# Last 96 gate and up rows of each expert repacked into fewer products, with one pass over 32 rows for both halves

## The chip, the cores and the metric

One core of a Trainium2 chip. The time is that of one execution in device microseconds (us); three runs of the kernel before gave 885.67, 889.65 and 894.78 us, median 889.65.

## The reference

The block computes, in float32, a state-space kernel from the inputs (h, 4096 tokens of 256 numbers), adds a layernorm and an attention of 16 heads, and then a mixture of experts:

```python
def _mlp(h, wg, wu, wd):
    return jax.nn.silu(h @ wg) * (h @ wu) @ wd      # 256 -> 352 -> 256
probs = softmax(x_tokens @ router_w + router_b)     # 16 experts, the best 2 per token
expert_inputs = zeros((16, 640, 256)).at[idx_flat, pos_c].add(x_pair)
expert_outputs = vmap(_mlp)(expert_inputs, w_gate, w_up, w_down)
return x + _mlp(x, sw_gate, sw_up, sw_down) + gathered.reshape(N, 2, d).sum(axis=1)
```

Only the 16 routed experts change. Each takes 640 rows (its capacity), has 352 hidden numbers, and gate and up matrices of 256 x 352.

## The kernel before

Three stages follow each other: `make_tokens` (the state-space kernel), `attend` (attention and routing), and `experts`. This change is in `experts` and in `ExpertWeights`, which holds the weights.

**Products in three parts.** Each float32 factor is split into a high part (rounded to the type of TensorE's fast products) and a low part (the rest). A product is then three: high by high, weight-low by high, high by row-low (`PARTS`). ScalarE makes the high part by a copy, VectorE the low part by a subtraction. Weights are split so too: `gate_up_high` and `gate_up_low` for one expert's gate and up matrices in one instruction each (128 partitions x 1408), `down_high` and `down_low` for its down matrix in two each.

**Units.** `UNITS` is a list of 25 units of work: 4 blocks of the shared MLP, the 16 experts, 5 more shared blocks. Each engine walks through this list in an order that is written out by hand; semaphores alone tie the engines together. TensorE runs `gate_up(i)` and then `down(i - 1)`, so that the down products of one unit lie behind the gate and up products of the next.

**Steps of an expert.** `gate_up` has six steps for an expert: two halves of 320 rows (`COLS`), and three blocks of hidden numbers (`FT`: 128, 128 and 96 wide). A step is 6 products for gate into one PSUM bank and 6 for up into another (two blocks of the depth of 256, three parts each), 72 products in an expert. There are two banks of either kind, used in turn (`q % 2`), so a step may only begin when VectorE has finished the step before the last (`hf_ready`). Between the steps stand the turns (transposes) of the rows of the next expert: 8 after the fourth step, 2 after the sixth. `down` makes 45 products of 256 columns into two banks in turn (`DB`); its third pair needs that the first has been copied out (`yb_ready`).

**The elementwise work of a step.** ScalarE: silu of the gate bank into `sg` (line 1974). VectorE: up bank times `sg` into `hf` (line 2068). ScalarE: high part of `hf` into `hid` (line 1927, `hid_high`). VectorE: low part (line 2011, `hid_low`). Between these stand, in each engine's own order, the split of the next expert's weights after step 2 (lines 1937 and 2017), the split of the down weights after step 3 (1943 and 2022), and the high and low parts of the next expert's rows (`x_high` line 1915, `x_low` line 1999) around steps 5 and 6.

**Rows in and out.** GpSimd fetches the 640 rows of an expert from DRAM with five indirect DMAs (line 2132), and adds its 640 output rows into DRAM with five others (`send`, line 2141). ScalarE scales the output rows out of PSUM into `yb` (`rows_out`, line 1955); that comes last in a unit, behind `hid_high` and `x_high`. The queue of SyncE loads each expert's weights with four DMAs (`ExpertWeights.load`).

Elsewhere in the kernel the scores of the attention are products on 48 or 50 of the array's 128 rows, two side by side (lines 1214 and 1218), its values are products with 32 columns of weights at four places side by side (line 1234), and line 1257 turns a tile into 16 partitions.

Of the kernel before, what the change touches and what calls it, by code (L numbers as in the profile page):

```python
# [551 lines left out]
def attend(nc, h_dram, weights, ident, bank_all, psum, h_tok, y_t, y_dram, wide_r, raw, router, shared_w):  # L552
# [43 lines left out]
    with ExitStack() as ctx:  # L596
# [268 lines left out]
        def _(act):  # L865
# [55 lines left out]
            for c in LOOPS:  # L921
                a, d, t, u = c + 3, c + 1, c - 1, c - 2
                for i in range(NP):
# [44 lines left out]
                    for k in {(C - 1, 7): (0,), (C, 1): (1, 2)}.get((c, i), ()):  # L968
                        act.wait_ge(sw_loaded, 64)
                        whole, high, low = shared_w.pieces(0, *shared_w.shared())[k]  # L970
                        A_(high, whole, ACT.Copy).then_inc(sw_high, 1)
# [5 lines left out]
        def _(dve):  # L977
# [74 lines left out]
            def shared_low(k):  # L1052
                dve.wait_ge(sw_high, k + 1)
                whole, high, low_ = shared_w.pieces(0, *shared_w.shared())[k]
                TT(low_, whole, high.bitcast(F32), ALU.subtract)
# [604 lines left out]
class ExpertWeights:  # L1660
# [3 lines left out]
    def __init__(self, sb, W):  # L1664
        self.w_gate, self.w_up, self.w_down, self.sw_gate, self.sw_up, self.sw_down = W
        E, D, F = self.w_gate.shape
        self.E, self.DT, self.FT, self.F, self.D = E, D // P, -(-F // P), F, D
        self.rest = F - (self.FT - 1) * P
        self.gu_cols = self.DT * 2 * F
# [8 lines left out]
    def region(self, k):  # L1678

        at, mid = 2 * self.cols * k, 2 * self.cols * k + 2 * self.gu_cols  # L1680
        return (self.split[:, at:mid].rearrange("p (l t g f) -> p l t g f", l=2, t=self.DT, g=2),
                self.split[:, mid:at + 2 * self.cols].rearrange("p (l t d) -> p l t d", l=2, t=self.FT))
# [15 lines left out]
    def load(self, sp, n, b, done):  # L1698

        wg, wu, wd = ((self.sw_gate, self.sw_up, self.sw_down) if n == self.E else  # L1700
                      (self.w_gate[n], self.w_up[n], self.w_down[n]))
        gu, dn = self.views(b)
        full = (self.FT - 1) * P
        for k, w in ((0, wg), (1, wu)):
            sp.dma_start(gu[:, :, k], w.rearrange("(t p) f -> p t f", p=P)).then_inc(done, 16)
        sp.dma_start(dn[:, 0:self.FT - 1], wd[0:full].rearrange("(t p) d -> p t d", p=P)).then_inc(done, 16)
        sp.dma_start(dn[0:self.rest, self.FT - 1], wd[full:]).then_inc(done, 16)

    def pieces(self, b, gu, dn):

        rgu, rdn = self.views(b)
# [5 lines left out]
def experts(nc, weights, router, ident, psum, h_tok, y_t, y_dram, sum_dram, out):  # L1717
# [38 lines left out]
    K = [FT * len(c) for c in COLS]  # L1756
    R = [(t + 1) // 2 for t in NT]
    NX = [XB if is_expert(i) else int(i > 0) for i in range(NU)]

# [8 lines left out]
    with ExitStack() as ctx:  # L1768
# [18 lines left out]
        hh_ready, hl_ready = sem("hh_ready"), sem("hl_ready")  # L1787
        d_ps, yb_ready, h_done = sem("d_ps"), sem("yb_ready"), sem("h_done")
# [22 lines left out]
        def split_of(i):  # L1811
# [5 lines left out]
                          for v in free for k in range(v.shape[1] // (4 * n))]  # L1817
        sums_bank, list_bank = psum[XB0][:, 0:router.NT * E], psum[XB0 + 1][:, 0:router.NSLOT]
# [4 lines left out]
        def _(pe):  # L1823
# [11 lines left out]
            def gate_up(i):  # L1835
# [7 lines left out]
                for j in range(K[i]):  # L1843
                    c0, cw = COLS[i][j // FT]
                    f = j % FT
                    q = GU[i] + j
                    need(pe, hf_ready, q - 1)
                    for g, bank in ((0, GB), (1, UB)):
                        m = 0
                        for dt in range(DT):  # L1850
                            for l, r in PARTS:
                                last = mm(psum[bank + q % 2][0:FW[f], 0:cw], gu[:, l, dt, g, f * P:f * P + FW[f]],  # L1852
                                          x_view(i, r)[:, dt, c0:c0 + cw], start=(m == 0), stop=(m == 3 * DT - 1))
                                m += 1
# [53 lines left out]
        def _(act):  # L1908
# [11 lines left out]
            def hid_high(i, j):  # L1920
                c0, cw = COLS[i][j // FT]
                f = j % FT
                q = GU[i] + j
                act.wait_ge(hf_ready, q + 1)
                if j == 0 and i >= 2:
                    act.wait_ge(d_ps, DN[i - 1])
                A_(hid[0:FW[f], i % 2, 0, f, c0:c0 + cw], hf[0:FW[f], q % 2, 0:cw], ACT.Copy).then_inc(hh_ready, 1)  # L1927

            def gate_up_high(n):
                i = unit_of(n)  # L1930
                act.wait_ge(w_in[n % 2], 64 * (n // 2 + 1))
                if n == 0:
                    act.wait_ge(router.list_ps, T // router.QT)
                if n >= 2:
                    act.wait_ge(gu_ps, GU[i - 1])
                whole, high, _ = weights.pieces((n + 1) % 2, *weights.expert(n))[0]
                A_(high, whole, ACT.Copy).then_inc(gw_hi, 1)

            def down_high(n):
                if n >= 2:  # L1940
                    act.wait_ge(d_ps, DN[unit_of(n) - 1])
                for whole, high, _ in weights.pieces((n + 1) % 2, *weights.expert(n))[1:]:
                    A_(high, whole, ACT.Copy).then_inc(dw_hi, 1)

            def rows_out(i):
                n = UNITS[i][1]
                for j in range(R[i]):
# [13 lines left out]
            for i in range(NU + 1):  # L1961
                if i < NU:
                    for j in range(K[i]):
                        f = j % FT
                        cw = COLS[i][j // FT][1]
# [8 lines left out]
                        A_(sg[0:FW[f], q % 2, 0:cw], psum[GB + q % 2][0:FW[f], 0:cw], ACT.Silu).then_inc(sg_ready, 1)  # L1974
# [9 lines left out]
                        if i == LAST + 1 and j == 0:  # L1984
                            rows_out(LAST)
                    hid_high(i, K[i] - 1)
                    if is_expert(i + 1):
                        for j in range(0 if K[i] == 3 else 2, XB):
                            x_high(i + 1, j)
                if i and is_expert(i - 1) and i - 1 != LAST:  # L1990
                    rows_out(i - 1)

        @block.vector
        def _(dve):
# [11 lines left out]
            def hid_low(i, j):  # L2006
                c0, cw = COLS[i][j // FT]
                f = j % FT
# [5 lines left out]
            def gate_up_low(n):  # L2014
                dve.wait_ge(gw_hi, n + 1)
                whole, high, low = weights.pieces((n + 1) % 2, *weights.expert(n))[0]
                TT(low, whole, high.bitcast(F32), ALU.subtract).then_inc(gw_lo, 1)

            def down_low(n):
                for k, (whole, high, low) in enumerate(weights.pieces((n + 1) % 2, *weights.expert(n))[1:]):  # L2020
# [36 lines left out]
            for i in range(NU + 1):  # L2057
                if i < NU:
                    for j in range(K[i]):
                        f = j % FT  # L2060
                        cw = COLS[i][j // FT][1]
                        q = GU[i] + j
                        if j == 4 and is_expert(i + 1):
                            x_low(i + 1, 0)
                            x_low(i + 1, 1)
                        dve.wait_ge(sg_ready, q + 1)
                        need(dve, hl_ready, q - 1)
                        TT(hf[0:FW[f], q % 2, 0:cw], psum[UB + q % 2][0:FW[f], 0:cw], sg[0:FW[f], q % 2, 0:cw],  # L2068
                           ALU.mult).then_inc(hf_ready, 1)
# [40 lines left out]
                    if is_expert(i + 1):  # L2110
                        for j in range(0 if K[i] == 3 else 2, XB):
# [73 lines left out]
def vision_tower_block(nc, x, log_dt, inv_A_real, A_imag, B_ri, W_qkv, b_qkv, W_out, b_out, router_w, router_b,  # L2185
# [13 lines left out]
    with ExitStack() as ctx:  # L2199
# [19 lines left out]
        experts(nc, weights, router, ident, psum, h_tok, y_t, y_dram, sum_dram, out)  # L2219
# [27 lines left out]
```

## Time and profile before

| | |
|---|---|
| median of three runs | 889.65 us |
| the profiled execution, time and span | 895.94 us, 894.0 us |
| TensorE (PE) busy | 813.9 us, 91% of the span |
| VectorE (DVE), ScalarE (ACT), GpSimd (POOL) busy | 615.5, 484.8 and 510.0 us |
| experts, from the first to the last one's first product | about 559 to 812 us of the span |
| one expert to the next | 17.0 us |

PEld is the load of weights into TensorE, which runs beside the products. PEclk is the share of TensorE's clock that was granted. A busy time of TensorE does not say that it works at its best rate, since matmuls overlap; starts are exact, ends are modelled.

### The profile page before, as it was taken

How to read it: one execution, taken by the hardware profiler on the slowest of the kernel's cores; microseconds unless marked ns; L12 is line 12 of the kernel's file. 1: busy time of each engine (PE TensorE's matmuls, PEld its weight loads, DVE VectorE, ACT ScalarE, POOL GpSimd, SP SyncE). 2: the span in 40 equal slices, each digit the busy share in tenths (PEclk: the TensorE clock that was granted, in tenths of full speed). 3: DMA queues.
4: the chain of work that ended last, by engine and by line, in shares of the span. 5: the costliest groups of instructions: out<-in, count | busy, mean ns of one | idle time of the engine just before them, and what ended most of it. 6: DMA issues, size and time to landing. Idle time of an engine off the chain costs nothing. (4 is left out here: it accounts for less than half of the span.)

```text
span 894.0 us, 19695 instructions
## 1 busy us (share of the span) xinstructions
PE 813.9 (91%) x7249; PEld 695.8 (78%) x7249; DVE 615.5 (69%) x1345; ACT 484.8 (54%) x1080; POOL 510.0 (57%) x657
## 2 busy tenths in 40 slices
PE   3265699999999999999999999999999999999998
PEld 3265576677777677777566778999999999999887
DVE  6999357688889989988662786764565565464276
ACT  5555222667776666666554233565665665665432
POOL 1999223435444547764454794477777777774700
PEclk9567699899999999999796999999999999999999
DMA  9333389776866565555302311366676667662582
GB/s 308 106 67 73 102 124 99 125 95 96 155 99 95 84 88 85 86 85 86 50 16 61 98 26 44 102 145 146 126 144 163 126 131 177 121 126 31 59 283 95
DMA packets 107526, 96.71 MB, mean 108 GB/s; under 512 B 30024, under 2 KB 104616, under 8 KB 107432
## 3 DMA queue, kind: packets, MB, share of 16 engines
q1 hardware_dynamic: 90584, 73.66, 39.3%
q0 software_dynamic: 15360, 21.15, 14.7%
q8 instruction: 59, 0.97, 0.5%
q10 hardware_dynamic: 1488, 0.66, 0.4%
q14 instruction: 35, 0.29, 0.1%
HBM read 40.99 MB, written 28.65 MB: 78 GB/s over the span
## 5 line engine op out<-in xcount | busy, mean ns | idle before, releaser
L1852 PE MATMUL bank<-xt,split 128*128 128x320 f32 (+4 forms) x1440 | 236.6, 321 | 1.0 <-issue 0.7
L1852 PEld LDWEIGHTS bank<-xt,split 128*128 128x128 f32 (+1 forms) x1440 | 214.9, 179 | 12.3 <-issue 1.8
L1026 DVE TENSOR_REDUCE mx<-bank 128x2 f32<-128x512 f32 x256 | 164.5, 685 | 43.6 <-PE bank L1214 43.2
L956 ACT ACTIVATE pr<-bank 128x512 f32<-128x512 f32 x256 | 139.7, 598 | 46.3 <-PE bank L1218 45.2
L2068 DVE TENSOR_TENSOR hf<-bank,sg 128x320 f32<-128x320 f32 (+5 forms) x123 | 63.6, 517 | 139.4 <-ACT sg L1974 137.3
L2141 POOL DMA_INDIRECT sum_scratch<-yb,sum_row x75 | 119.1, 1588 | 50.1 <-ACT yb L1955 32.1
L1974 ACT ACTIVATE sg<-bank 128x320 f32<-128x320 f32 (+5 forms) x123 | 56.7, 461 | 126.2 <-PE bank L1852 123.2
L1886 PE MATMUL bank<-split,hid 128*128 128x256 f32 (+1 forms) x1008 | 124.9, 282 | 0.0
L1886 PEld LDWEIGHTS bank<-split,hid 128*128 128x128 f32 (+1 forms) x1008 | 121.2, 189 | 0.5
L2132 POOL DMA_INDIRECT xg<-y_scratch,sum_row x80 | 85.5, 1069 | 44.5 <-issue 19.8
L1214 PE MATMUL bank<-split 48*128 48x256 f32 x512 | 101.3, 313 | 10.0 <-DVE mx L1026 5.7
L1218 PE MATMUL bank<-split 50*128 50x256 f32 x512 | 103.7, 318 | 0.5 <-ACT pr L956 0.3
L1214 PEld LDWEIGHTS bank<-split 48*128 48x128 f32 x512 | 71.2, 189 | 39.0 <-issue 19.3
L445 PE MATMUL bank<-w_pow,g_all 64*64 64x64 f32 x1024 | 39.5, 343 | 41.3 <-DVEq L352 37.8
L1218 PEld LDWEIGHTS bank<-split 50*128 50x128 f32 x512 | 72.7, 193 | 4.1 <-ACT pr L956 3.1
L790 POOL TENSOR_TENSOR vare<-mv,eps 128x2 f32<-128x2 f32 x32 | 6.2, 195 | 121.2 <-DVE mv L993 121.2
L1234 PE MATMUL bank<-pr,va 128*32 128x256 f32 x1024 | 74.2, 411 | 0.1
L445 PEld LDWEIGHTS bank<-w_pow,g_all 64*64 64x64 f32 x1024 | 38.4, 247 | 42.4 <-ACT w_pow L222 22.1
L1927 ACT ACTIVATE hid<-hf 128x320 fp32r<-128x320 f32 (+5 forms) x123 | 60.0, 488 | 12.1 <-DVE hf L2068 12.1
L2011 DVE TENSOR_TENSOR hid<-hf,hid 128x320 fp32r<-128x320 f32 (+5 forms) x123 | 63.6, 517 | 2.9 <-ACT hid L1927 0.3
L1179 PE MATMUL bank<-xt,wqk 128*128 128x256 f32 x360 | 50.9, 292 | 1.7 <-DVE raw L1016 1.1
L1179 PEld LDWEIGHTS bank<-xt,wqk 128*128 128x128 f32 x360 | 45.3, 192 | 5.7 <-issue 2.9
(228 smaller groups left out, 1380.6 us busy)
## 6 DMA issues: line engine op xcount, KB each, us to landing
split<-raw SPq DMA_DIRECT2D x189, 128.0 KB, 4.8
raw<-in_L_ffn_w_gate_dram SPq DMA_DIRECT2D x16, 352.0 KB, 3.8
raw<-in_L_ffn_w_up_dram SPq DMA_DIRECT2D x16, 352.0 KB, 4.4
sum_scratch<-zero SPq DMA_DIRECT2D x1, 4736.0 KB, 17.5
y_scratch<-y SPq DMA_DIRECT2D x16, 256.0 KB, 3.0
raw<-in_L_ffn_w_down_dram SPq DMA_DIRECT2D x16, 256.0 KB, 4.8
h_scratch<-h_out SPq DMA_DIRECT2D x30, 128.0 KB, 2.8
out_dram<-h_tok SPq DMA_DIRECT2D x7, 512.0 KB, 3.3
```

Source lines behind the costliest of these rows:

```text
L445: last = nc.tensor.matmul(psum[2 * b + s][64 * j:64 * j + 64, q * LB:(q + 1) * LB], g_all[h, r, :, :, g * GP + 2 * q + j].rearrange("p c a ...
L956: A_(pr[:, 2 * (i % 4) + k].rearrange("p t s -> p (t s)"), psum[S2B + k], ACT.Exp, scale=SCALE).then_inc(p_ready, 1)
L1026: nc.vector.tensor_reduce(mx[:, :, 2 * j + k], psum[S1B + k].rearrange("p (t s) -> p t s", t=QT), AX.X, ALU.max).then_inc(s1_max, 1)
L1179: last = mm(out, l, r, start=(k == 0), stop=(k == len(pairs) - 1))
L1214: last1 = mm(psum[S1B + k][:, q * S:(q + 1) * S], qs(n1)[r, h1 + k, q * P:(q + 1) * P], ks(n1)[r, h1 + k], start=True, stop=True)
L1218: last2 = mm(psum[S2B + k][:, q * S:(q + 1) * S], ks(c)[r, h2 + k, q * P:(q + 1) * P], qs(c)[r, h2 + k], start=True, stop=True)
L1234: last = mm(psum[POB][32 * j:32 * j + 32, (g % 2) * S:(g % 2 + 1) * S], va[:, n % NV, kt, 17 * h:17 * h + 32], pr[:, h % 8, kt], start=(kt ...
L1852: last = mm(psum[bank + q % 2][0:FW[f], 0:cw], gu[:, l, dt, g, f * P:f * P + FW[f]], x_view(i, r)[:, dt, c0:c0 + cw], start=(m == 0), stop ...
L1886: last = mm(psum[DB + q % 2][:, (s % 2) * D:(s % 2 + 1) * D], hid[0:FW[f], i % 2, l, f, s * P:(s + 1) * P], dn[0:FW[f], r, f], start=(m == ...
L2011: TT(hid[0:FW[f], i % 2, 1, f, c0:c0 + cw], hf[0:FW[f], q % 2, 0:cw], hid[0:FW[f], i % 2, 0, f, c0:c0 + cw].bitcast(F32), ALU.subtract).th ...
L2132: G.indirect_dma_start(xg[:, n % 2, s], None, y_dram, bass.IndirectOffsetOnAxis(ap=sum_row[:, NS * n + s:NS * n + s + 1], axis=0)).then_in ...
L2141: G.indirect_dma_start(sum_dram, bass.IndirectOffsetOnAxis(ap=sum_row[:, NS * n + s:NS * n + s + 1], axis=0), out_rows(n, s), None, comput ...
```

## The change

For the experts alone, the last 96 columns of gate and of up are stored in another order, and the last block of hidden numbers is computed in another way.

- **Order of steps.** The two full blocks of both halves come first (four steps), then the last block of either half (two steps).
- **The first product group of a last step** takes 128 columns of weights: the last 64 gate columns and the last 64 up columns side by side, in three parts, 6 products. Gate comes out on partitions 0 to 63 of the gate bank, up on 64 to 127.
- **The second group** takes the remaining 32 gate and 32 up columns, high and low parts side by side (128 columns of weights), 4 products in all: two of the full width with the rows' high part, and between them two with 64 columns of weights (the high parts alone) and the rows' low part. So the sum of high by high and high by low is on partitions 0 to 63 of the up bank, and weight-low by high on 64 to 127. An expert has 4 x 12 + 2 x 10 = 68 products.
- **Elementwise.** ScalarE copies partitions 64 to 127 of the up bank into `sg` in both last steps. After the second one VectorE adds both halves (64 partitions x 640), ScalarE takes the silu of 32 partitions x 640, VectorE the product of 32 x 640. Only then are both last steps told as finished (`hf_ready` by 2). The silu and the product of the wide group are for 64 partitions.
- **Order on ScalarE and VectorE.** `x_high` and `x_low` of the third piece stand between the pieces of this chain; the first copy of `rows_out` of the expert before stands ahead of the last two `hid_high`.
- **Weights.** The split of gate and up is three instructions for one on each engine (1024, 256 and 128 columns), and the last rows of the down matrix are loaded by two DMAs for one.

```diff
+        cut = self.F - self.tail                       # ExpertWeights.load
+        sp.dma_start(dn[0:self.tail, self.FT - 1], wd[cut:]).then_inc(done, 16)
+        sp.dma_start(dn[self.tail:self.rest, self.FT - 1], wd[full:cut]).then_inc(done, 16)
...
+    STEPS = [[(c, f) for c in cols for f in range(FT - 1)] + [(c, FT - 1) for c in cols] for cols in COLS]
+    H, FULL = weights.tail, F - weights.rest
+    HALVES = 2
...
+                    else:                              # gate_up, the last block
+                        main, narrow = gu
+                        for m, (dt, l, r) in enumerate(parts):
+                            mm(gate[:, 0:cw], main[:, l, dt, 2 * FULL:], x[r][:, dt], start=(m == 0),
+                               stop=(m == len(parts) - 1))
+                        mm(up[:, 0:cw], narrow[:, 0], x[0][:, 0], start=True, stop=False)
                         for dt in range(DT):
+                            mm(up[0:H, 0:cw], narrow[:, dt, 0:H], x[1][:, dt], start=False, stop=False)
+                        for dt in range(1, DT):
+                            last = mm(up[:, 0:cw], narrow[:, dt], x[0][:, dt], start=False, stop=(dt == DT - 1))
...
-                whole, high, _ = weights.pieces((n + 1) % 2, *weights.expert(n))[0]
-                A_(high, whole, ACT.Copy).then_inc(gw_hi, 1)
+                for whole, high, _ in weights.expert_pieces(n)[:weights.GU]:
+                    last = A_(high, whole, ACT.Copy)
+                last.then_inc(gw_hi, 1)
...
+                        if packed:                     # ScalarE
+                            A_(sg[H:, q % 2, 0:cw], psum[UB + q % 2][H:, 0:cw], ACT.Copy).then_inc(tail_low, 1)
+                        A_(sg[0:rows, q % 2, 0:cw], psum[GB + q % 2][0:rows, 0:cw], ACT.Silu).then_inc(sg_ready, 1)
+                        if packed and j == K[i] - 1:
+                            if is_expert(i + 1):
+                                for k in range(2, XB):
+                                    x_high(i + 1, k)
+                            act.wait_ge(tail_sums, UNITS[i][1] + 1)
+                            A_(narrow_gate, narrow_gate, ACT.Silu).then_inc(tail_gate, 1)
+                            if is_expert(i - 1):
+                                rows_out(i - 1, range(1))
                         if j:
                             hid_high(i, j - 1)
...
-                if i and is_expert(i - 1) and i - 1 != LAST:
-                    rows_out(i - 1)
+                if is_expert(i) and is_expert(i - 1):
+                    rows_out(i - 1, range(1, R[i - 1]))
...
+                        if packed and j == K[i] - 1:   # VectorE
+                            dve.wait_ge(tail_low, HALVES * (UNITS[i][1] + 1))
+                            TT(narrow_sum, narrow_ups, narrow_sum, ALU.add).then_inc(tail_sums, 1)
                         dve.wait_ge(sg_ready, q + 1)
...
+                        else:
+                            TT(hf[0:H, q % 2, 0:cw], psum[GB + q % 2][H:, 0:cw], sg[0:H, q % 2, 0:cw], ALU.mult)
+                        if packed and j == K[i] - 1:
+                            if is_expert(i + 1):
+                                for k in range(2, XB):
+                                    x_low(i + 1, k)
+                            dve.wait_ge(tail_gate, UNITS[i][1] + 1)
+                            TT(hf[H:FW[f], :, 0:cw], narrow_up, narrow_gate, ALU.mult).then_inc(hf_ready, HALVES)
```

## Rows read from the trace of the kernel before

**Rows 1.** The page's first part: engine, busy us (share of the span) and instructions.
```profile
PE 813.9 (91%) x7249; PEld 695.8 (78%) x7249; DVE 615.5 (69%) x1345; ACT 484.8 (54%) x1080; POOL 510.0 (57%) x657
```
**Rows 2.** Busy time by window: PE, PEld, DVE, ACT, POOL, granted clock, DMA share, GB/s.
```profile
640.00:660.00 20.00, 20.00 (x153) 19.98 (x152) 9.64 (x21) 11.68 (x26) 15.49 (x12) 1.00 0.64 129
```
**Rows 3.** Chain of waits, 600 to 680 us, one expert: start, us, engine and line.
```profile
641.84 7.04 PE bank L1852 x48
648.88 0.87 PE bank L1831 x8
649.76 3.53 PE bank L1852 x24
653.28 0.22 PE bank L1831 x2
653.50 5.33 PE bank L1886 x45
658.84 7.04 PE bank L1852 x48
```
**Rows 4.** Chain of waits from 820 us to the end, its shares.
```profile
by line: PE bank L1852 54.6%; PE bank L1886 40.1%; issue 0.9%; DVE h_tok L2122 0.9%
```
**Rows 5.** Timeline of PE, 306 to 309 us: start, us, line, out<-in.
```profile
306.33 0.28 PE L1214 MATMUL bank<-split 48*128 48x256 f32 x1
...
306.45 0.28 PE L1214 MATMUL bank<-split 48*128 48x256 f32 x1
...
306.66 1.68 PE L1179 MATMUL bank<-wv,xt 128*128 128x256 f32 x12
308.27 0.38 PE L1214 MATMUL bank<-split 48*128 48x256 f32 x1
...
308.50 0.28 PE L1214 MATMUL bank<-split 48*128 48x256 f32 x1
```
**Rows 6.** Timeline of PE, 192 to 195 us.
```profile
192.47 1.70 PE L1179 MATMUL bank<-wo,ot 128*128 128x256 f32 x12
194.00 0.38 PE L1257 MATMUL bank<-ident,ms 128*16 128x128 f32 x2
194.31 0.38 PE L1214 MATMUL bank<-split 48*128 48x256 f32 x1
```
**Rows 7.** Timeline of PE, 298 to 301 us.
```profile
298.65 1.07 PE L1234 MATMUL bank<-pr,va 128*32 128x256 f32 x16
299.65 0.39 PE L1257 MATMUL bank<-ident,ms 128*16 128x128 f32 x2
299.87 0.60 PE L1263 MATMUL bank<-ident,o_sb 128*128 128x128 f32 x4
```
**Rows 8.** Timeline of all engines in one expert, 640 to 660 us.
```profile
643.97 1.37 ACT L1937 ACTIVATE split<-raw 128x1408 fp32r<-128x1408 f32 x1
...
645.40 0.44 ACT L1974 ACTIVATE sg<-bank 128x320 f32<-128x320 f32 x1
...
646.28 1.62 DVE L2017 TENSOR_TENSOR split<-raw,split 128x1408 fp32r<-128x1408 f32 x1
...
648.47 0.49 DVE L2068 TENSOR_TENSOR hf<-bank,sg 96x320 f32<-96x320 f32 x1
...
649.51 3.77 PE L1852 MATMUL bank<-xt,split 128*128 128x320 f32 x24
...
650.21 0.48 DVE L2068 TENSOR_TENSOR hf<-bank,sg 128x320 f32<-128x320 f32 x1
...
655.22 0.41 DVE L1999 TENSOR_TENSOR xt<-bank,xt 128x256 fp32r<-128x256 f32 x1
655.68 0.84 ACT L1955 ACTIVATE yb<-bank,best 128x256 f32<-128x256 f32 x2 [0.63 <-PE bank L1886]
657.29 1.62 POOL L2141 DMA_INDIRECT sum_scratch<-yb,sum_row  x1 [1.17 <-ACT yb L1955]
```
**Rows 9.** Timeline of PE, 560 to 576 us: the unit ahead of the first expert.
```profile
571.02 2.37 PE L1886 MATMUL bank<-split,hid 128*128 128x256 f32 x18
```

More of the change, by code:

```diff
@@ L969, in _ @@
                         act.wait_ge(sw_loaded, 64)
-                        whole, high, low = shared_w.pieces(0, *shared_w.shared())[k]
+                        whole, high, low = shared_w.shared_pieces(0)[k]
                         A_(high, whole, ACT.Copy).then_inc(sw_high, 1)
@@ L1668, in __init__ @@
         self.rest = F - (self.FT - 1) * P
+        self.tail = P // 2
         self.gu_cols = self.DT * 2 * F
@@ L1714, in pieces, with expert_pieces, experts @@
                 (rdn[0:r, f], dn[0:r, 0, f], dn[0:r, 1, f])]
-def experts(nc, weights, router, ident, psum, h_tok, y_t, y_dram, sum_dram, out):
+    def expert_pieces(self, n):
+        (rgu, rdn), (gu, dn) = self.views((n + 1) % 2), self.expert(n)
+        r, f = self.rest, self.FT - 1
+        whole, last = self.F - self.rest, self.F - self.tail
+        (main, narrow), n = gu, 2 * (self.rest - self.tail)
+        return [
+            (rgu[:, :, :, 0:whole],) + tuple(main[:, l, :, 0:2 * whole].rearrange("p t (g f) -> p t g f", g=2)
+                                             for l in range(2)),
+            (rgu[:, :, :, last:],) + tuple(main[:, l, :, 2 * whole:].rearrange("p t (g f) -> p t g f", g=2)
+                                           for l in range(2)),
+            (rgu[:, :, :, whole:last],) + tuple(narrow[:, :, n * l:n * (l + 1)].rearrange("p t (g f) -> p t g f", g=2)
+                                                for l in range(2)),
+            (rdn[:, 0:f], dn[:, 0, 0:f], dn[:, 1, 0:f]), (rdn[0:r, f], dn[0:r, 0, f], dn[0:r, 1, f])]
+def experts(nc, weights, router, ident, bank_all, psum, h_tok, y_t, y_dram, sum_dram, out):
     E, D, F, CAP = weights.E, weights.D, weights.F, router.CAP
@@ L1941, in down_high, with rows_out @@
                     act.wait_ge(d_ps, DN[unit_of(n) - 1])
-                for whole, high, _ in weights.pieces((n + 1) % 2, *weights.expert(n))[1:]:
+                for whole, high, _ in weights.expert_pieces(n)[weights.GU:]:
                     A_(high, whole, ACT.Copy).then_inc(dw_hi, 1)
-            def rows_out(i):
+            def rows_out(i, parts):
                 n = UNITS[i][1]
-                for j in range(R[i]):
+                for j in parts:
                     q = DN[i] + j
@@ L2015, in gate_up_low @@
                 dve.wait_ge(gw_hi, n + 1)
-                whole, high, low = weights.pieces((n + 1) % 2, *weights.expert(n))[0]
-                TT(low, whole, high.bitcast(F32), ALU.subtract).then_inc(gw_lo, 1)
+                for whole, high, low in weights.expert_pieces(n)[:weights.GU]:
+                    last = TT(low, whole, high.bitcast(F32), ALU.subtract)
+                last.then_inc(gw_lo, 1)
             def down_low(n):
-                for k, (whole, high, low) in enumerate(weights.pieces((n + 1) % 2, *weights.expert(n))[1:]):
+                for k, (whole, high, low) in enumerate(weights.expert_pieces(n)[weights.GU:]):
                     dve.wait_ge(dw_hi, 2 * n + k + 1)
@@ L2109, in _ @@
                         router.indices(link, list_bank, sum_row[:], rows_ready)
-                    if is_expert(i + 1):
-                        for j in range(0 if K[i] == 3 else 2, XB):
+                    if is_expert(i + 1) and not is_expert(i):
+                        for j in range(XB):
                             x_low(i + 1, j)
```

79 lines of the change are left out of this document (49 added, 30 removed).

## The prediction

> **What bounds the kernel now.** I read the shares first: TensorE is busy for 91% of the span, the next engine for 69% [rows 1]. Shares mix stages, so the window view came second: between 640 and 660 us, in the middle of the experts, TensorE has 20.00 of 20 us at a granted clock of 1.00, ScalarE 11.68, VectorE 9.64 and GpSimd 15.49 [rows 2]. The chain of waits says whether busy means bound: over a whole expert it never leaves TensorE. From 641.84 to 658.84 us it is 48 products, 8 turns, 24 products, 2 turns, 45 down products and the next expert's first product [rows 3]. So an expert costs TensorE's own 17.00 us, and what TensorE issues decides. A product of 320 columns takes 7.04 / 48 = 0.147 us, a down product 5.33 / 45 = 0.118 us. After the experts the chain is TensorE too: 54.6% + 40.1% of the rest [rows 4]. What an expert saves there comes off the end, 16 times.
>
> **Removed.** Four products of 72 in each expert: 4 x 0.147 x 16 = 9.4 us. That is the whole possible gain, 1.05% of the time.
>
> **Added on TensorE: products with 64 columns of weights.** In each last step the array goes from full-width products to two of 64 columns and back: two changes of width, 2 x 2 x 16 = 64 in all. No row shows a change to 64 columns, so I bound one. Upper end: the attention's changes between full products and products on half of the rows. Products of 256 columns start 0.12 us apart (306.33, 306.45). Going to full-width ones, the next start comes 0.21 us later (306.66). The 12 there last 1.61 us up to the next change, where 12 x 0.118 = 1.42, and after that change the second product comes 0.23 us behind the first (308.27, 308.50) [rows 5]. So in and out costs 0.09 + 0.19 + 0.11 = 0.39 us, some 0.195 us a change: about 0.09 ahead of the first new product, 0.10 between it and the second. Lower end: the turns into 16 partitions use 16 columns of weights, and nothing is lost at them. 12 products from 192.47 to 194.00 us are 1.53 us, that is 12 x 0.118 plus the 0.10 behind the change ahead of them, and 0.01 [rows 6]; two turns and then four full-width ones start at 299.65 and 299.87, 0.11 us each [rows 7]. A gain by a change is excluded, as nothing is taken away in one. But these are turns and not sums. The products with 32 columns of weights (line 1234) are ordinary ones, and they don't leave freely: 16 of them, four side by side, last 1.00 us until the turn behind them may start [rows 7], and that turn has few columns as well.
>
> I take the cost as real. For the way back: 0.09 + 0.10. For the way in: 0.09, and half of the 0.10, as an estimate, since half as many columns are loaded. That is 0.33 us for each last step against 2 x 0.147 = 0.29 us saved, and 32 x 0.33 = 10.6 us in all. The ends are 0 and 32 x 0.39 = 12.5 us; with only the 0.09 in both directions it would be 5.8 us.
>
> The Trainium skill (TensorEngine Tiling, "Key Properties") states it against this change: switching the mode of the array's tiles drains TensorE. By it the low end of 0 is out; rows 5 agree with it (0.09 us ahead of the first product), rows 6 do not show it.
>
> **Added on ScalarE and VectorE around step 2.** The split of gate and up becomes three instructions, on an engine 1.37 us (ScalarE) and 1.62 us (VectorE) for the same 1408 columns [rows 8]. Two more starts cost more than nothing and less than two whole instructions of 256 columns, 0.41 us each [rows 8]; I take 0.2 us, since only the start is new and not the columns. What hides it is TensorE's lead: VectorE ends the third step at 648.47 + 0.49 = 648.96 us and TensorE begins the fifth at 649.51, 0.55 us later; it ends the fourth at 650.69, and the sixth step begins 12 x 0.147 after the fifth, at 651.27, 0.58 us later [rows 8]. The new fifth step has 10 products, so the lead there is 0.58 - 0.29 = 0.29 us if nothing is lost in it. Both leads cover 0.2 us: no cost. With 0.8 us on VectorE they would not.
>
> **Added behind the last step.** A chain: copy of 64 partitions (0.44 us, as a silu of 320 columns), sum of 640 columns, silu of 640, product of 640. By 320 columns taking 0.44 on ScalarE and 0.49 on VectorE [rows 8], 640 take at most twice that: 0.44 + 0.98 + 0.88 + 0.98 = 3.3 us, and some waits between engines. Until it ends TensorE may not begin the next expert, since both last steps are told together. Cover: the 45 down products of the expert before, 5.33 us [rows 3]. For the first expert the unit ahead has 18 down products, 2.37 us [rows 9], minus 0.3 gained: up to 0.9 us once, I take 0.4. What queues behind: the last two `hid_high` and `hid_low`, which TensorE needs only behind the next expert's products (some 10 us later).
>
> **Moved: rows out.** The first `rows_out` now stands ahead of two `hid_high`. Before, ScalarE stood idle 0.63 us for TensorE ahead of it, at 655.68 us, 2.2 us behind the start of the down products [rows 3, 8]; the new chain leaves ScalarE free (0.44 + 0.98 + 0.88 = 2.3) at about that time. So the rows leave no sooner; the move only keeps them from leaving later. It could hold TensorE at the third pair of the down products, 36 x 0.118 = 4.2 us behind their start; 2.2 + 0.84 = 3.1 us leaves 1.1 us. GpSimd needs 17.00 - 1.17 + 0.3 = 16.1 us an expert (it waited 1.17 us for ScalarE's rows [rows 8], and keeps about 0.3 of that between any two of its instructions); the new period is at least 17.00 - 0.59 = 16.41. It becomes no bound. The fifth load of weights is one more issue of SyncE per expert; DMA engines are 64% used [rows 2]: nothing.
>
> **Sum.** -9.4 + 10.6 + 0.4 = +1.6 us. The profiled execution took 895.94 us (span 894.0), 6.3 us over the median; the experts ran in it at the full clock [rows 2], so the difference lies elsewhere and the sum holds for the median: 889.65 + 1.6 = 891 us. By its ends for the change of width, this case is 886.4 (5.8 us) to 893.2 (12.5 us).
>
> **Rivals.**
>
> A. A change of width costs nothing. For it: rows 6, and that the products keep the array's full depth, unlike those of rows 5. Against it: line 1234's way out. Time: -9.4 + 0.4 = -9.0, 880.7 us.
>
> B. The products of 64 columns run at half the rate, which ends slower. Place: the 64 products in the last steps. The row is that of line 1234: four side by side, 16 in 1.00 us or some 0.23 us for four of 256 columns, twice the 0.118 of a full-width one [rows 7]. Price: 64 x 0.147 = 9.4 us on top: 901 us. It decides as soon as a product of 64 columns starts its successor over about 0.25 us later. Against it: four streams ran there at once, here one does, and those are products of full float32, not of the fast type.
>
> C. VectorE's queue. If the split in three costs 0.4 us or more on either engine (narrow pieces, many short runs), the third step's product comes after 649.51 us and the fourth's after the shortened fifth step: about 0.35 us an expert, 5.6 us. It bites only where A holds, as a longer fifth step gives the lead back: 880.7 + 5.6 = 886 us.
>
> D. The change does what it says only for the profile of TensorE's count: 68 products, while GpSimd at 16.1 us becomes the longest once DMAs are 4% denser. Then the period can't fall below some 16.5 to 17 us: 882 to 890 us. For it: only 0.3 us of room. Against it: it can lag through the whole stage, as its last three turns have nothing to fetch.
>
> **How the numbers follow.** About 1% (8.9 us) is what a measurement can tell from no change here. My case (changes of width eat the saving) 0.50, A 0.27, B 0.10, C and D together 0.13. A lies right at the bound of 1% and counts half as faster, half as the same; B counts as slower but for a small part; my own case spreads over both sides of zero, with 0.02 to 0.03 beyond either bound by the noise of the runs. That gives faster 0.17, same 0.71, slower 0.12. The range reaches to A below, 879.5, with some noise, and above to the upper end of my case and its noise, 896; B and the lower half of A's noise stay out. My case alone: 886 to 893.5.
>
> **What would show it.** Right: the two products of 64 columns and the full one behind them start 0.2 us or more behind their forerunners at two places in each last step; a last step lasts 1.7 to 1.9 us, not 1.47; the period stays at 17.0 to 17.1 us; the chain of waits never leaves TensorE. A: last steps of 1.47 us, period 16.4. B: three products in a row 0.28 us apart. C: the fifth or sixth step begins behind VectorE's product (line 2068 of before) and not behind TensorE. D: GpSimd without an idle wait for ScalarE's rows. If the next expert's first product waits for the last `hf`, my cover of 5.33 us was wrong.

## The result: 0.94% less, where no change was forecast

| | before | after |
|---|---|---|
| median of 20 runs | 888.53 us | 884.12 us (873.95 to 886.78) |
| profiled execution, time and span | 895.94, 894.0 us | 886.76, 885.0 us |
| granted clock of that execution, mean | 0.943 | 0.944 |
| TensorE, VectorE, ScalarE, GpSimd busy | 813.9, 615.5, 484.8, 510.0 us | 802.6, 646.2, 511.6, 512.2 us |
| one expert to the next | 16.99 us | 16.32 to 16.40 us |

The ratio of the times is 0.9906, with an interval of 0.9879 to 0.9933. The change is clear of zero, just under the 1% that the prediction calls measurable, and down where 1.6 us up was forecast. The time itself lies in the prediction's whole range (879.5 to 896), but only because that range reaches down to rival A; my likeliest case, 886 to 893.5, does not hold it. The runs of either kernel fall in two groups some 9 us apart (by their medians 887.1 and 895.0 us before, 876.5 and 885.8 after), by something ahead of the experts, so the medians in the table differ by less than the ratio says, ratios are taken within a set, and the step from one expert to the next is the sharper reading.

The busy times of the page's first part and of one window tell little of the cause: TensorE lost 11.3 us, the others gained, and the windows still have TensorE at 20.00 of 20 us at a granted clock of 1.00, as in [rows 2]. The window (TensorE, weight loads, VectorE, ScalarE, GpSimd, clock, DMA share, GB/s):

```profile
640.00:660.00 20.00, 20.00 (x150) 19.95 (x149) 12.45 (x30) 14.38 (x34) 16.34 (x13) 1.00 0.68 133
```

The chain of waits answers it. It is the chain of the changed kernel over one expert, and answers to [rows 3]: L1897 is now the wide steps, L1902 the six gate-and-up products of a last step, L1904 the first full-width narrow product, L1906 the two of 64 columns, L1908 the full-width one behind them, L1869 the turns and L1940 the down products. Columns are start, us, engine, line and count:

```profile
655.85 7.04 PE bank L1897 x48
662.89 0.87 PE bank L1869 x8
663.76 0.88 PE bank L1902 x6
664.64 0.15 PE bank L1904
664.79 0.29 PE bank L1906 x2
665.08 0.15 PE bank L1908
665.23 0.88 PE bank L1902 x6
666.11 0.14 PE bank L1904
666.25 0.29 PE bank L1906 x2
666.54 0.15 PE bank L1908
666.68 0.22 PE bank L1869 x2
666.90 5.26 PE bank L1940 x45
672.17 7.04 PE bank L1897 x48
```

A last step is 665.23 - 663.76 = 1.47 us for ten products, 0.147 us each, with the 64-column ones at 0.29 / 2 = 0.145. The product behind them starts at once too. An expert takes 672.17 - 655.85 = 16.32 us against 17.00 in [rows 3], and the chain still never leaves TensorE. From the first expert's first product to the start of the last 54 down products of the kernel it is 875.11 - 559.29 = 315.82 us, before 884.12 - 559.41 = 324.71: 8.9 us less, which is nearly the whole difference of the two spans (9.0). This is rival A of the prediction. What stays to be found out is why the change of width, which I priced at 0.33 us for each last step, cost nothing.

### The profile page after: what moved, and what is told of

The parts are those of the page before. It is cut to its first block and busy times, and to the rows that moved or that the text cites. A ratio compares the mean times of both kernels' runs of the same rounds, so it can differ in the third digit from the quotient of the medians.

```text
span 885.0 us, 19743 instructions
## 1 busy us (share of the span) xinstructions
PE 802.6 (91%) x7185; PEld 684.3 (77%) x7185; DVE 646.2 (73%) x1409; ACT 511.6 (58%) x1160; POOL 512.2 (58%) x657
## 5 line engine op out<-in xcount | busy, mean ns | idle before, releaser
L2218 POOL DMA_INDIRECT sum_scratch<-yb,sum_row x75 | 126.3, 1684 | 38.5 <-issue 19.2
L1940 PE MATMUL bank<-split,hid 128*128 128x256 f32 (+1 forms) x1008 | 124.5, 282 | 0.0
L1940 PEld LDWEIGHTS bank<-split,hid 128*128 128x128 f32 (+1 forms) x1008 | 120.8, 189 | 0.5
L1897 PE MATMUL bank<-xt,split 128*128 128x320 f32 x768 | 115.5, 309 | 1.1 <-DVE hf L2146 1.1
L2137 DVE TENSOR_TENSOR hf<-bank,sg 128x320 f32<-128x320 f32 (+4 forms) x91 | 48.2, 530 | 91.4 <-ACT sg L2031 89.4
L1897 PEld LDWEIGHTS bank<-xt,split 128*128 128x128 f32 x768 | 112.9, 188 | 1.5 <-issue 1.5
L2209 POOL DMA_INDIRECT xg<-y_scratch,sum_row x80 | 80.1, 1001 | 45.3 <-issue 21.9
L1891 PE MATMUL bank<-xt,split 128*128 128x512 f32 (+3 forms) x288 | 61.0, 367 | 0.7 <-issue 0.7
L1891 PEld LDWEIGHTS bank<-xt,split 128*128 128x128 f32 (+1 forms) x288 | 46.2, 179 | 11.4 <-issue 1.1
```

The source lines that it names most:

```text
L1891: last = mm(bank[0:FW[f], 0:cw], gu[:, l, dt, g, f * P:f * P + FW[f]], x[r][:, dt], start=(m == 0), stop=(m == len(parts) - 1))
L1897: last = mm(bank[:, 0:cw], gu[0][:, l, dt, at:at + P], x[r][:, dt], start=(m == 0), stop=(m == len(parts) - 1))
L1940: last = mm(psum[DB + q % 2][:, (s % 2) * D:(s % 2 + 1) * D], hid[0:FW[f], i % 2, l, f, s * P:(s + 1) * P], dn[0:FW[f], r, f], start=(m == ...
L2209: G.indirect_dma_start(xg[:, n % 2, s], None, y_dram, bass.IndirectOffsetOnAxis(ap=sum_row[:, NS * n + s:NS * n + s + 1], axis=0)).then_in ...
L2218: G.indirect_dma_start(sum_dram, bass.IndirectOffsetOnAxis(ap=sum_row[:, NS * n + s:NS * n + s + 1], axis=0), out_rows(n, s), None, comput ...
```

## The experiments

All start from the changed kernel. Where a ratio is given, it is to the kernel before, in the same set of runs. "The step" below is the time from one expert's first wide product to the next expert's, read over the experts behind the first two.

**Is the gain the four products?** Two products whose result is overwritten go ahead of each last step, so that an expert has 72 again.

```diff
+                        for _ in range(2):
+                            mm(gate[:, 0:cw], main[:, 0, 0, 2 * FULL:], x[0][:, 0], start=True, stop=True)
                         for m, (dt, l, r) in enumerate(parts):
```

> The changed kernel with two more products in each last step: the first gate product is issued three times, the first two as groups of their own that the third overwrites, so an expert has 72 products again and all the rest of the change stays. Theory T (the gain is four products of 0.147 us an expert, and all else costs nothing): the period of an expert goes back to 17.0 us (4 x 0.147 = 0.59 more than the changed kernel's 16.4), time about 9.4 us over the changed kernel, ratio to the kernel before 1.000 to 1.002 (about 1 us of wait at the first expert stays). Rival R (the gain came from the rows that leave earlier or from the new order of steps): period stays below 16.7 us, ratio 0.99 to 0.995.

Measured: ratio 0.9975 (0.9931 to 1.0018), no difference from before that can be told. That interval still holds a part of the rival's 0.99 to 0.995; the step, 16.90 to 16.98 us where the rival has less than 16.7, decides. The chain of waits:

```profile
643.52 5.33 PE bank L1942 x45
...
656.76 0.29 PE bank L1902 x2
657.06 0.88 PE bank L1904 x6
...
660.49 5.26 PE bank L1942 x45
```

The down products (L1942) start 660.49 - 643.52 = 16.97 us apart in this expert, and the two extra products (L1902) stand in the chain with 0.29 us, twice per expert. So the gain is the count of products; all the new work on ScalarE and VectorE and the moved rows are in this kernel too, and its step is within 0.1 us of the kernel before.

**Do changes of width cost anything if there are twice as many?** The two 64-column products are put apart, each between full-width ones: four changes in a last step instead of two.

```diff
+                        mm(up[:, 0:cw], narrow[:, 0], x[0][:, 0], start=True, stop=False)
                         for m, (dt, l, r) in enumerate(parts):
...
-                        mm(up[:, 0:cw], narrow[:, 0], x[0][:, 0], start=True, stop=False)
-                        for dt in range(DT):
-                            mm(up[0:H, 0:cw], narrow[:, dt, 0:H], x[1][:, dt], start=False, stop=False)
+                            if m in (1, 3):
+                                mm(up[0:H, 0:cw], narrow[:, m // 2, 0:H], x[1][:, m // 2], start=False, stop=False)
```

> The changed kernel with the two products of 64 columns apart, each between two gate products of the full width, so that each last step has four changes of width and not two; still 10 products. Theory T (a change of width between products of the fast type costs nothing): last step 1.47 us, period 16.4 us, the same time as the changed kernel, ratio to the kernel before 0.989 to 0.993. Rival W (a change costs, and in the changed kernel it is hidden behind something): 64 changes more; at 0.09 to 0.195 us each 5.8 to 12.5 us more, ratio 0.997 to 1.004.

Measured: ratio 0.9937 (0.9893 to 0.9981), which fits both theories; the step, 16.39 to 16.41 us against 16.32 to 16.40 of the changed kernel, decides. The chain of waits in one last step (L1906 are the 64-column products):

```profile
663.32 0.15 PE bank L1901
663.47 0.29 PE bank L1903 x2
663.76 0.15 PE bank L1906
663.91 0.29 PE bank L1903 x2
664.21 0.15 PE bank L1906
664.35 0.29 PE bank L1903 x2
664.65 0.15 PE bank L1908
```

Each piece is a multiple of 0.147 us, whatever stood ahead of it. At my 0.165 us a change the four added ones would be 0.66 us per expert; at most 0.09 is there, and the kernel without any change of width, below, has the same 16.39 to 16.41 us.

**Is the half-depth price of [rows 5] real at this place, and of the same size?** One gate product in each last step sums over 64 of the 128 rows of the array (the other half of that part is left out).

```diff
+                            rows = slice(0, H if m == 1 else P)
-                            mm(gate[:, 0:cw], main[:, l, dt, 2 * FULL:], x[r][:, dt], start=(m == 0),
+                            mm(gate[:, 0:cw], main[rows, l, dt, 2 * FULL:], x[r][rows, dt], start=(m == 0),
```

> The changed kernel in which the second of the six gate products of each last step sums over 64 rows of depth for 128 (it leaves the lower half of that one low part out), with full products ahead and behind: a change of depth in place of a change of width, two in each last step, 64 in all. Theory T (what costs is a change of the array's depth, as at the attention's products, not one of width): 0.09 us ahead of the product and about 0.10 us behind it, and the same on the way back, 0.39 us a step: period about 17.2 us, 12.5 us over the changed kernel, ratio to the kernel before 1.002 to 1.006. Rival W (depth and width behave alike, and one product amid others of the same kind costs nothing): period 16.4 us, ratio 0.989 to 0.993.

Measured: ratio 1.0026 (0.9983 to 1.0069), the step 17.09 to 17.17 us. The chain of waits:

```profile
664.76 1.27 PE bank L1903 x6
...
666.61 1.27 PE bank L1903 x6
```

Six products take 1.27 us instead of 0.88: 0.39 us for one in and out, exactly the 0.09 + 0.19 + 0.11 that I had read from [rows 5]. So that reading was right, and a fast product can pay it here; two such visits per expert undo the whole gain. Half depth costs, fewer columns do not. Nor does every lesser depth: a third of the 45 down products use 96 of the 128 rows, in five visits, and five times 0.39 us on top of 45 products 0.12 us apart [rows 5] would be some 7.3 us, where the 45 take 5.33.

**Is the changed kernel also full speed with no change of width at all?** The two products take all 128 columns (the low part of the weights meets the low part of the rows too, a fourth part that the kernel drops).

```diff
-                            mm(up[0:H, 0:cw], narrow[:, dt, 0:H], x[1][:, dt], start=False, stop=False)
+                            mm(up[:, 0:cw], narrow[:, dt], x[1][:, dt], start=False, stop=False)
```

> The changed kernel in which the two products with the rows' low parts take all 128 columns of the narrow weights and not the 64 high ones, so that no width changes at all (the sum gains the product of both low parts, far below the rounding). Theory T (a change of width between products of the fast type is free): the same, last step 1.47 us, period 16.3 to 16.4 us, ratio to the kernel before 0.989 to 0.993. Rival W (part of the cost is there, but hidden or spread): period shorter by 4 x 0.09 = 0.36 us, 5.8 us less than the changed kernel, ratio 0.983 to 0.987.

Measured: ratio 0.9891 (0.9842 to 0.994), the step 16.39 to 16.41 us. The interval holds the changed kernel's 0.9906, but a part of the rival's 0.983 to 0.987 too. The step decides: the rival wants it 0.36 us shorter, and it is no shorter than the changed kernel's, so what the change of width costs is within this measurement nothing.

**What was line 1234, then?** Its products of 32 columns did not leave freely [rows 7]. They differ from the new ones in type (plain float32), in width, in standing side by side and in their place in the array. Four runs take these one at a time. The first only declares the 64-column products as plain float32, which takes two records for a product:

```diff
-                            mm(up[0:H, 0:cw], narrow[:, dt, 0:H], x[1][:, dt], start=False, stop=False)
+                            mm(up[0:H, 0:cw], narrow[:, dt, 0:H].bitcast(F32), x[1][:, dt].bitcast(F32), start=False, stop=False)
```

> The changed kernel in which the two products of 64 columns are of plain float32 and not of the fast type, at the same place of the array. This asks why the products of line 1234 don't leave freely. A plain product goes in two passes of about 2 x 320 / 2.4 GHz = 0.267 us (the products of line 1234 have 0.215 us for 256 columns), so two products last 1.07 us for 0.29 and an expert 16.4 + 2 x 0.78 = 17.95 us if nothing else is lost. Theory P (it is the plain type that holds the next one up, or the change between types): the full product behind starts about 0.36 us after the last pass, 0.10 late, period about 18.2 us or more. Theory S (it is the place or the side by side): it starts 0.27 us after the last pass, period 17.95 us.

The second does the same at full width:

```diff
+                            mm(up[:, 0:cw], narrow[:, dt].bitcast(F32), x[1][:, dt].bitcast(F32), start=False, stop=False)
```

> As the run with the plain type, but with all 128 columns of the narrow weights, so that the type changes and the width does not. In that run a visit to two plain products of 64 columns cost 0.088 + 0.051 + 0.093 + 0.107 = 0.34 us beside their own passes of 0.269 us. Theory N (the array is divided only for narrow products of the plain type; the change of type alone is free): the passes stay, the 0.34 us goes, period 16.38 + 4 x (0.538 - 0.147) = 17.95 us. Theory P (the change between the types is what costs): the same period as the run with 64 columns, 18.6 us.

Measured: 921.43 us with a step of 18.58 us for the narrow ones, 911.56 us with 17.96 to 17.97 us for the full-width ones, one run each. The timeline of TensorE, first of the narrow ones, from L1904 to the next group's start (start, us, line, tile columns, count):

```profile
677.09 0.30 PE L1904 MATMUL bank<-xt,split 128*128 128x320 f32 x1
677.33 1.29 PE L1906 MATMUL bank<-xt,split 128*64 128x320 f32 x4
678.55 0.42 PE L1908 MATMUL bank<-xt,split 128*128 128x320 f32 x1
678.80 1.04 PE L1902 MATMUL bank<-xt,split 128*128 128x320 f32 x6
```

And of the full-width ones:

```profile
673.44 0.31 PE L1904 MATMUL bank<-xt,split 128*128 128x320 f32 x1
...
674.81 1.04 PE L1902 MATMUL bank<-xt,split 128*128 128x320 f32 x6
```

Start to start, the narrow visit (the time from L1904 to the next group) is 678.80 - 677.09 = 1.71 us and the full-width one 674.81 - 673.44 = 1.37. The latter is 2 x 0.147 for the two fast products and 4 x 0.269 for the four records, with nothing left over: a change of type alone is free. The other 0.34 us is the price of being narrow. Of it, 0.09 lie ahead of the narrow records (0.24 us from L1904 to L1906, where 0.147 is usual), 0.14 between their first start and that of L1908 (1.22 us, where four records are 1.08), and 0.10 behind L1908 (0.25 us).

The third run puts the narrow plain products at the upper half of the array's columns (the sum of both halves, which is what is used, stays the same), the fourth issues each as two of 32 columns side by side:

```diff
+                            mm(up[H:, 0:cw], narrow[:, dt, 0:H].bitcast(F32), x[1][:, dt].bitcast(F32), start=False, stop=False)
```

> As the run with the plain type, but the two products of 64 columns write partitions 64 to 127, so they sit on the other half of the array's columns (VectorE adds both halves later, the result is the same). Theory S (a place other than the first makes a real change of the array's division): 0.09 to 0.20 us more on the way in and on the way out than at the first place, 0.4 to 0.8 us more an expert than the run with the plain type at the first place. Theory P (the type alone): the same period as that run.

```diff
+                            for c in (0, H // 2):
+                                mm(up[c:c + H // 2, 0:cw], narrow[:, dt, c:c + H // 2].bitcast(F32), x[1][:, dt].bitcast(F32),
+                                   start=False, stop=False)
```

> As the run with the plain type at the first place, but each product of 64 columns is two of 32, at the first and the second of four places, as line 1234 has four. Theory S (side by side is what costs): the pair runs together, about 0.53 us for both passes, and the full product behind starts 0.10 us or more late, which the run with 64 columns at the first place does not show. Theory P (the type alone): the way out costs the same as in that run. If the two don't overlap, four products last 2.1 us a step and an expert about 20 us.

Measured: the step is 18.57 to 18.67 us (922.59 us) and 18.54 to 18.55 us (911.35 us). By the step, which is sharper than two single times, place adds at most 0.09 us per expert, side by side nothing. The visit in the timeline of the side-by-side kernel is 669.03 - 667.34 = 1.69 us:

```profile
667.34 0.30 PE L1904 MATMUL bank<-xt,split 128*128 128x320 f32 x1
667.57 1.27 PE L1907 MATMUL bank<-xt,split 128*32 128x320 f32 x8
...
669.03 1.04 PE L1902 MATMUL bank<-xt,split 128*128 128x320 f32 x6
```

**And is it the width alone, if narrower still, in the fast type?** The products take 32 columns (the other 32 are left out).

```diff
+                            mm(up[0:H // 2, 0:cw], narrow[:, dt, 0:H // 2], x[1][:, dt], start=False, stop=False)
```

> The changed kernel in which the two products of 64 columns take only the first 32 (the other 32 high by row-low products are left out): a still narrower product of the fast type. Theory N (a product of the fast type never divides the array's columns): 0.147 us between all starts of a last step, period 16.3 to 16.4 us. Rival (64 columns happened to be wide enough): a visit costs up to 0.34 us, period up to 17.1 us.

Measured: 877.48 us in one run, the step 16.32 to 16.39 us. In the timeline the visit takes 0.58 us (671.54 to 672.12), four products at their usual rate:

```profile
671.54 0.30 PE L1904 MATMUL bank<-xt,split 128*128 128x320 f32 x1
671.68 0.45 PE L1906 MATMUL bank<-xt,split 128*32 128x320 f32 x2
671.98 0.31 PE L1908 MATMUL bank<-xt,split 128*128 128x320 f32 x1
672.12 1.04 PE L1902 MATMUL bank<-xt,split 128*128 128x320 f32 x6
```

So neither width nor type costs alone, and place and standing side by side add next to nothing. Products that are narrow and of plain float32 cost 0.34 us for an in and out, and half depth costs 0.39 in the fast type. This holds for products: the turns of [rows 6] are of plain float32 and 16 columns wide too (line 1257 of the kernel before), and lose nothing. The Trainium skill (TensorEngine Tiling (Array Packing), "Key Properties") says that a change of the tiling mode drains TensorE. The visits at half depth and with narrow plain products, with their gaps at both ends, agree with that; the narrow fast products between full ones, at 64 and at 32 columns, show no such stop. The measurement decides: here these are free. Whether they change the mode at all, and why the type decides, is not shown by any run; the fast type at another place of the array was not tried.

**Was the order of the rows out needed?** The change puts the first `rows_out` ahead of the last two `hid_high`; the prediction said that the move "only keeps them from leaving later". This puts all of it back to the end.

```diff
-                            if is_expert(i - 1):
-                                rows_out(i - 1, range(1))
...
-                    rows_out(i - 1, range(1, R[i - 1]))
+                    rows_out(i - 1, range(R[i - 1]))
```

> The changed kernel with all of an expert's rows_out at the end of the unit again, behind the last two high parts of hid, where the kernel before had them. Theory T (the earlier place is needed, since the new chain moves the last high parts back): the first rows are copied about 1.7 us later (from about 2.4 to 4.1 us behind the start of the down products, until 5.0), and TensorE, which needs their bank 4.2 us behind that start, waits 0.7 to 0.9 us in each of 14 or 15 experts: 10 to 13 us over the changed kernel, period 17.1 to 17.3 us, ratio to the kernel before 1.000 to 1.004. Rival (GpSimd and the banks have room enough): the same time as the changed kernel, ratio 0.989 to 0.993.

Measured: ratio 1.0001 (0.9957 to 1.0044), the step 17.07 to 17.08 us: 0.7 us more per expert, the whole gain. The timeline of all engines around the down products (in brackets: idle time and what ended it):

```profile
641.35 0.83 ACT L1980 ACTIVATE hid<-hf 96x320 fp32r<-96x320 f32 x2 [1.07 <-DVE hf L2144]
...
642.09 1.54 ACT L2009 ACTIVATE yb<-bank,best 128x256 f32<-128x256 f32 x4
642.96 1.11 PEld L1940 LDWEIGHTS bank<-split,hid 128*128 128x128 f32 x9 [0.64 <-ACT yb L2009]
642.96 1.32 PE L1940 MATMUL bank<-split,hid 128*128 128x256 f32 x9 [0.43 <-ACT yb L2009]
```

ScalarE waits 1.07 us for the narrow product, then makes two high parts, and only then copies rows. The last nine down products, the third pair's, wait for the first copy to free their bank: 0.43 us behind the modelled end of the products ahead, and 0.64 us for the load of their weights. By starts, the 36 ahead of them begin at 638.02 us and at 0.118 us each would be through at 642.27, so the nine start 0.69 us late, which is the whole loss. ScalarE and VectorE are now on the chain. So the move is no side matter: without it the four products bring nothing.

## Why the prediction was wrong, point by point

- **The step that failed** is "I take the cost as real": 0.33 us for each last step, +10.6 us in all. It measured 0. The rows that I went by differ from the new products in something that matters: those of [rows 5] have half of the depth, and line 1234 [rows 7] is narrow in plain float32. Both of these costs are real (0.39 and 0.34 us a visit); they do not carry over. [Rows 6] gave the right answer, but those turns share neither type nor operation with the new products, so to go by them would have been luck. The nearer rows I overlooked: a third of the experts' own gate and up products were already narrower than the rest, fast, of full depth, sums, and on the chain itself:

```profile
L1852 PE MATMUL bank<-xt,split 128*128 128x320 f32 x768 | 121.9, 310 | 0.3 <-DVE xt L1999 0.3
L1852 PE MATMUL bank<-xt,split 128*96 128x320 f32 x384 | 61.5, 309 | 0.0
```

  Twelve of the 48 products of 7.04 us in [rows 3] have 96 columns, and the changed kernel's 48, all of 128 columns, take 7.04 us as well: those changes of width cost nothing, though from 96 columns to 64 it would still have been a guess. With 0 in its place the sum is -9.0 us, or -1.0%, against -0.94%.
- **The removed products**: -9.4 us forecast. The step fell by 0.59 to 0.67 us per expert, 9.4 to 10.7 us for 16 (up to 0.07 of it lies in the 45 down products, 5.26 or 5.33 us, for which no run shows a reason); putting products back took it away again.
- **The first expert**: 0.4 us taken, "up to 0.9" allowed. TensorE waited 1.07 us there, in its timeline behind the 18 down products of the shared unit, for the narrow product (line 2146). In the kernel before it already waited 0.27 us at this place, for the next expert's rows, so 0.80 us were added: twice the term, inside its bound. The first line is of the kernel before:

```profile
573.66 7.27 PE L1852 MATMUL bank<-xt,split 128*128 128x320 f32 x48 [0.27 <-DVE xt L1999]
...
570.33 2.38 PE L1940 MATMUL bank<-split,hid 128*128 128x256 f32 x18
573.78 7.28 PE L1897 MATMUL bank<-xt,split 128*128 128x320 f32 x48 [1.07 <-DVE hf L2146]
```

- **The chain behind the last step**: 3.3 us forecast, under a cover of 5.33. In the timeline below it ends at 652.76 + 0.82 = 653.58 us, 3.31 us behind the start of the down products at 650.27, and nothing waits for it but at the first expert. That 3.3 was met is luck: it was meant for the four instructions alone, at twice the time of 320 columns, with waits on top. They took 0.43 + 0.82 + 0.74 + 0.82 = 2.81 us, and the waits 0.50. **The split in three**: +0.2 us forecast; 1.55 against 1.37 and 1.75 against 1.62 us [rows 8], hidden. Rival C did not come, nor did B: the 64-column products start at the full rate, 0.145 us apart.
- **Rows out**: "no sooner" holds. The first copy is 652.68 - 650.27 = 2.41 us behind the first down product; before it was 655.68 - 653.26 = 2.42 us, from the start of the down products in the same view, shown below, to the copy in [rows 8]. What I did not see is how much hangs on it: the price of leaving it at the end, 0.7 us an expert, stood in no term of mine, though I named the third pair of down products as the place.
- **GpSimd (rival D)**: its sign showed and its cost did not. The first sends of two experts start at 638.74 and 655.14 us, 16.40 apart, and ahead of the second there is only the 0.30 us that it keeps between any two, where [rows 8] had 1.17 us of waiting for ScalarE. TensorE does not wait for it. That GpSimd's own work fills the step is not shown: the fourth of the five sends lasts 2.15 us and the others 1.55 to 1.62, and in the kernel with the rows last, at a step of 17.07 us, it lasts 2.03 though GpSimd there waits 1.1 us for ScalarE. What stretches it stays open.

The timeline of all engines for these points, in its first line of the kernel before, then of the changed one:

```profile
653.26 5.58 PE L1886 MATMUL bank<-split,hid 128*128 128x256 f32 x45
...
638.74 1.62 POOL L2218 DMA_INDIRECT sum_scratch<-yb,sum_row  x1 [0.30 <-issue]
641.59 1.55 ACT L1990 ACTIVATE split<-raw 128x1024 fp32r<-128x1024 f32 x3
643.91 1.75 DVE L2081 TENSOR_TENSOR split<-raw,split 128x1024 fp32r<-128x1024 f32 x3
...
650.27 5.58 PE L1940 MATMUL bank<-split,hid 128*128 128x256 f32 x45
650.34 0.43 ACT L2030 ACTIVATE sg<-bank 64x320 f32<-64x320 f32 x1 [0.21 <-PE bank L1908]
650.94 0.82 DVE L2133 TENSOR_TENSOR sg<-bank,sg 64x640 f32<-64x640 f32 x1
651.79 0.74 ACT L2037 ACTIVATE sg<-sg 32x640 f32<-32x640 f32 x1 [0.30 <-DVE sg L2133]
652.68 0.84 ACT L2009 ACTIVATE yb<-bank,best 128x256 f32<-128x256 f32 x2 [0.15 <-PE bank L1940]
652.76 0.82 DVE L2146 TENSOR_TENSOR hf<-sg 32x640 f32<-32x640 f32 x1
655.14 1.62 POOL L2218 DMA_INDIRECT sum_scratch<-yb,sum_row  x1 [0.30 <-issue]
```

The copy, the sum, the silu and the product (L2030, L2133, L2037, L2146) follow each other within 0.3 us; a row of 640 columns takes less than twice one of 320 (0.74 and 0.82 against 0.44 and 0.49 in [rows 8]). ScalarE copies its first rows between the silu and the product.

No kernel that was run beats the changed one by more than the measurement can tell.

## What to carry to other kernels

When a row of the trace is to price an operation that the trace does not have, list in what the two differ (depth, columns, type, place, neighbours), and ask which row shares the properties that the change leaves alone; the nearest by name need not be it, and here it stood on the chain itself. Where the chain of waits is one engine throughout, the count of its instructions times their price is the forecast, and a guess that eats all of it needs a row of its own. And when a change moves a copy that frees a buffer, price the order without the move too: here it was worth as much as the products.

## What the runs showed of the hardware

- Fast products of 64 and of 32 columns of weights between products of 128 columns start 0.14 to 0.15 us apart at 320 columns, as full-width ones do, two or four changes in a step alike; so did products of 96 columns in the kernel before.
- The same narrow products of 64 columns in plain float32 take about 0.34 us more for each visit, at two places and as pairs of 32; at full width they take 0.269 us a record and nothing for the change of type. Turns of plain float32 into 16 columns lose nothing [rows 6].
- A fast product on half of the array's depth costs 0.39 us for an in and out; on 96 of the 128 rows, in the down products, there is no such cost.
- GpSimd's ten indirect DMAs of an expert can stand 0.30 us apart over the whole step of 16.40 us, with TensorE's chain still untouched.
